# Softmax sums inverted by GpSimd as a power, with additions, norm sums, weight loads and the next x moved, in a cross-attention and ternary feed-forward kernel

### What is the reference?

```python
def attention(x, context, ...):          # x here is the layer norm of the input
    img_ctx, txt_ctx = context[:, :257], context[:, 257:]
    q = rms_norm(x @ q_w + q_b, nq_s).reshape(B, S, H, D)          # 4, 512, 16, 128
    k_txt = rms_norm(txt_ctx @ k_w + k_b, nkt_s).reshape(B, -1, H, D)
    v_txt = (txt_ctx @ v_w + v_b).reshape(B, -1, H, D)
    out_txt = sdpa(q, k_txt, v_txt)      # softmax(q k^T / sqrt(128)) v
    k_img = rms_norm(img_ctx @ ki_w + ki_b, nki_s).reshape(B, -1, H, D)
    v_img = (img_ctx @ vi_w + vi_b).reshape(B, -1, H, D)
    out_img = sdpa(q, k_img, v_img)
    return (out_txt + out_img).reshape(B, S, 2048) @ o_w + o_b
...
x = x + attention(layernorm(x), ctx, ...)      # x: 4 x 512 x 512
x = x + ffn(layernorm(x), w1, w2, w3)          # ternary weights, 8-bit activations, hidden 1408
```

### What does the change do?

The inverse of each pair of softmax sums is made by GpSimd, as the sum to the power of minus one, and no longer by VectorE's reciprocal. GpSimd adds the output bias to x behind the K tiles of a head and not ahead of its Q tiles, and the load of that x stands behind two weight loads in its queue. The loads of weights in the core are issued by ScalarE, so they go through another DMA queue than the transposes of the probabilities. The next batch's x is loaded in the core (into space of the keys of finished heads), and its layer norm, transposes and splits move from the K part of the head to the end of the core, there between the last four output tiles. The Q norm's sum is taken after the sixth K tile, where it was taken after the second, and the K norm's sum after the first V tile.

```diff
+        minus = sb("minus", [P, 2], F32)
...
-        x_raw = vt_raw[:, 6144:8192].rearrange("p (t n) -> p t n", t=NT)
-        c_raw0 = vt_raw[:, 0:2048].rearrange("p (t n) -> p t n", t=NT)
+        c_rows = [vt_raw[:, 0:2048].rearrange("p (t n) -> p t n", t=NT),
+                  vt_raw[:, 6144:8192].rearrange("p (t n) -> p t n", t=NT)]
 
         def c_raw(b):
-            return x_raw if b else c_raw0
+            return c_rows[min(b, 1)]
+
+        x_kt = head_unit(kt, 0).rearrange("p a (t n) -> p a t n", t=2)
+
+        def x_tile(b, t):
+
+            return x_kt[:, t // 2, t % 2, :] if b else c_rows[1][:, t, :]
+
+        def x_loaded(b):
+
+            return 16 + 32 * b
...
-        x_bank = [bank[5], bank[6], bank[7], bank[4]]
+        c_bank = [bank[5], bank[6], bank[7], bank[4]]
+
+        def x_bank(b, k):
+
+            return bank[k % 3] if b else c_bank[k]
...
+        STATS_SLOT, ROOT_SLOT, XN_SLOT = 66, 69, 71
...
-                sp.dma_start(x_raw, x_view[b]).then_inc(s_xin, 16)
+                if b == 0:
+                    sp.dma_start(c_rows[1], x_view[0]).then_inc(s_xin, 16)
+                else:
+                    for a in range(2):
+                        sp.dma_start(x_kt[:, a], x_view[b][:, 2 * a:2 * a + 2, :]).then_inc(s_xin, 16)
...
-                sp.wait_ge(s_lnm, 8 * b)
-                sp.wait_ge(s_mid, 16 * b)
-                sp.dma_start(xres[:, :, :], x_view[b]).then_inc(s_xres, 16)
                 sp.wait_ge(s_qk, 32 * b + 4)
                 load(WK, 0)
                 sp.wait_ge(s_qk, 32 * b + 8)
                 load(WKI, 0)
-                if b < NB - 1:
-                    sp.wait_ge(s_itr, 8 * b + 8)
-                    sp.wait_ge(s_cmx, b + 1)
-                    load_x_raw(b + 1)
+                sp.wait_ge(s_lnm, 8 * b)
+                sp.wait_ge(s_mid, 16 * b)
+                sp.dma_start(xres[:, :, :], x_view[b]).then_inc(s_xres, 16)
...
                     if u == 0:
-                        sp.wait_ge(s_v, 16 * b + 4)
-                        load(WV, 2)
-                        load(WVI, 2)
                         row(b, 0)
                     if u == 1:
                         row(b, 1)
-                    if u == 3:
-                        sp.wait_ge(s_v, 16 * b + 8)
-                        load(WV, 3)
-                        load(WVI, 3)
                     if u == 7:
                         row(b, 2)
-                    if u == 11:
-                        sp.wait_ge(s_v, 16 * b + 12)
-                        load(WO, 0)
-                        load(WO, 1)
                     if u == 15:
                         row(b, 3)
-                    if u == 27:
-                        sp.wait_ge(s_v, 16 * b + 16)
-                        load(WO, 2)
-                        load(WO, 3)
-                    if u == 44 and b < NB - 1:
-                        sp.wait_ge(s_op, 16 * b + 4)
-                        load(WQ, 0)
-                    if u == 60 and b < NB - 1:
-                        sp.wait_ge(s_op, 16 * b + 8)
-                        load(WQ, 1)
+                    if u == 36 and b < NB - 1:
+                        sp.wait_ge(s_smm, NU * b + 16)
+                        load_x_raw(b + 1)
...
+            pool.memset(minus[:, :], -1.0).then_inc(s_identb, 1)
...
-                if b:
-                    add_bias(b)
...
+                else:
+                    add_bias(b)
...
+                        pool.wait_ge(s_exp, n + 1)
+                        pool.wait_ge(s_identb, 4)
+                        pool.tensor_tensor(srec[:, n % 8, :], ssum[:, n % 8, :], minus[:, :], ALU.pow)\
+                            .then_inc(s_rec, 1)
                         pool.wait_ge(s_rec, n + 1)
...
-                    if j == 3:
+                    if j == 7:
                         act.wait_ge(s_ssr, 2 * b + 1)
                         act.activation(rq[:, 1, :], rq[:, 0, :], ACT.Sqrt).then_inc(s_sqn, 1)
-                    if j == 6 and b < NB - 1:
-                        layernorm_root(b + 1)
-                    if j == 12 and b < NB - 1:
-                        x_high(b + 1)
...
+            def load(w, c):
+
+                j, _ = PLACE[w, c]
+                act.dma_start(ws[:, j], w_split[w, c].rearrange("p a (k n) -> p a k n", k=NK)).then_inc(s_wl[j], 16)
+
+            def weights(b, s):
+
+                if s == 3:
+                    if b == 0:
+                        for t in range(6):
+                            act.wait_ge(s_wst[t], 16 * [e[2] for e in SPLITS].count(t))
+                    act.wait_ge(s_v, 16 * b + 4)
+                    load(WV, 2)
+                    load(WVI, 2)
+                if s == 10:
+                    act.wait_ge(s_v, 16 * b + 8)
+                    load(WV, 3)
+                    load(WVI, 3)
+                if s == 17:
+                    act.wait_ge(s_v, 16 * b + 12)
+                    load(WO, 0)
+                    load(WO, 1)
+                if s == 33:
+                    act.wait_ge(s_v, 16 * b + 16)
+                    load(WO, 2)
+                    load(WO, 3)
+                if s == 50 and b < NB - 1:
+                    act.wait_ge(s_op, 16 * b + 4)
+                    load(WQ, 0)
+                if s == 66 and b < NB - 1:
+                    act.wait_ge(s_op, 16 * b + 8)
+                    load(WQ, 1)
...
+                    weights(b, s)
...
+                    if b < NB - 1 and s == ROOT_SLOT:
+                        layernorm_root(b + 1)
                     if b == NB - 1 and s == FFN_SLOT:
                         ffn_start()
+                if b < NB - 1:
+                    x_high(b + 1)
...
-                    if j == 2:
+                    if j == 6:
                         q_norm_sum(b)
-                    if j == 4 and b < NB - 1:
-                        layernorm_statistics(b + 1)
-                    if j == 5:
+                    if j == 9:
                         q_norm(b)
-                    if j == 8 and b < NB - 1:
-                        layernorm(b + 1)
-                    if j == 13 and b < NB - 1:
-                        x_low(b + 1)
...
-                    u = s - LAG_REC
-                    if 0 <= u < NU:
-                        n = NU * b + u
-                        dve.wait_ge(s_exp, n + 1)
-                        dve.reciprocal(srec[:, n % 8, :], ssum[:, n % 8, :]).then_inc(s_rec, 1)
...
+                    if b < NB - 1 and s == STATS_SLOT:
+                        layernorm_statistics(b + 1)
+                        dve.wait_ge(s_rlo, 4 * b + 4)
+                        step(dve.memset(acc_q[:, :], 0.0))
+                    if b < NB - 1 and s == XN_SLOT:
+                        layernorm(b + 1)
                     if b == NB - 1 and s == FFN_SLOT + 1:
                         ffn_start()
-                if b < NB - 1:
-                    dve.wait_ge(s_rlo, 4 * b + 4)
-                    step(dve.memset(acc_q[:, :], 0.0))
                 for i in range(NT):
                     job_read(b, ("o", NC - 1, i))
+                    if b < NB - 1 and i == 1:
+                        x_low(b + 1, (0, 1, 2))
+                    if b < NB - 1 and i == 2:
+                        x_low(b + 1, (3,))
...
-            def transpose_x(b):
+            def transpose_x(b, ks=range(NK)):
 
                 pe.wait_ge(s_xn, 4 * b + 4)
-                for k in range(NK):
+                for k in ks:
+                    if b and k == 3:
+                        pe.wait_ge(s_ilo, 8 * b + 1)
...
-                    if j == 1:
+                    if j == 5:
                         pe.wait_ge(s_acc, 32 * b + 16)
                         for t in range(NT):
                             mm = pe.matmul(bank[4][:, t:t + 1], acc_q[:, t * P:(t + 1) * P], ones[:, 0:1],
                                            start=True, stop=True)
                         mm.then_inc(s_ssq, 1)
-                    if j == 10 and b < NB - 1:
-                        pe.wait_ge(s_ssr, 2 * b + 1)
-                        transpose_x(b + 1)
+
+            def k_norm_sum(b):
                 pe.wait_ge(s_acc, 32 * b + 32)
-                if b < NB - 1:
-                    pe.wait_ge(s_ilo, 8 * b + 12)
-                else:
-                    pe.wait_ge(s_ssr, 2 * b + 1)
+                pe.wait_ge(s_ssr, 2 * b + 1)
...
+                    if job[2] == 0:
+                        k_norm_sum(b)
...
+                    if b < NB - 1 and i == 1:
+                        wait(pe, s_raw, NU * (b + 1))
+                        transpose_x(b + 1, (0, 1, 2))
+                    if b < NB - 1 and i == 2:
+                        transpose_x(b + 1, (3,))
```

More of the change, by code:

```diff
@@ L538, in first_head @@
                 load_raw(WV, 2)
-                load_x_raw(1)
                 store_split(5)
@@ L568, in first_head @@
                 sp.dma_start(xres[:, :, :], x_view[0]).then_inc(s_xres, 16)
-                for t in range(6):
```

(34 more changed lines are left out.)

### What did one profiled run look like?

One profiled execution on the slowest core, in us unless ns is written; L12 is line 12 of the kernel. 1 busy time (PEld: TensorE's weight loads), 2 busy tenths in 40 slices (PEclk: granted clock), 3 DMA queues, 4 the chain that ended last, 5 costly groups with the idle time before them and its releaser, 6 DMA issues.

```text
span 1512.7 us, 22481 instructions
## 1 busy us (share of the span) xinstructions
PE 1254.2 (83%) x6431; PEld 631.2 (42%) x6447; DVE 1131.0 (75%) x2997; ACT 907.5 (60%) x2048; POOL 498.6 (33%) x1002
## 2 busy tenths in 40 slices
PE   2866449999987888899887899999788988978886
PEld 1344313434444743333346533344366433434443
DVE  4888666899537578997276689892576889958886
ACT  4468755777245556775274567761654777727775
POOL 0221102545332224453132144540321444524542
PEclk9978769999998999999988999999789999998999
DMA  9366666777663638787816477788254777761001
GB/s 354 120 223 253 227 253 167 169 168 146 158 206 83 229 142 206 169 149 135 268 57 216 167 189 168 143 153 234 82 162 170 188 164 168 132 241 43 28 28 42
DMA packets 343376, 249.60 MB, mean 165 GB/s; under 512 B 290625, under 2 KB 307649, under 8 KB 328162
## 3 DMA queue, kind: packets, MB, share of 16 engines
q1 hardware_dynamic: 343000, 248.22, 59.1%
q10 hardware_dynamic: 266, 0.08, 0.0%
HBM read 138.91 MB, written 36.86 MB: 116 GB/s over the span
## 4 chain that ended last, share of the span: by engine, by line
DVE 27%; PE 16%; issue 15%; DMA 12%; ACT 9%; POOL 5%; SPq 1%; DVEq 0%; POOLq 0%; ACTq 0%
DMA pt<-wide 8%; DVE wide L1553 5%; PE psum L1710 5%; PE psum L1712 5%; PE psum L1711 5%; ACT buf L1019 4%; DVE buf L1537 3%; POOL snmax L779 3%; DMA x_mid<-xres 2%; DVE acc_q L1356 2%; DVE qt L1654 2%; DVE qt L1625 1%; PE psum L1923 1%; DVE qt L1652 1%; DMA xres<-in_x_dram 1%
## 5 line engine op out<-in xcount | busy, mean ns | idle before, releaser
L1019 ACT ACTIVATE buf<-buf,snmax 128x257 f32<-128x257 f32 (+1 forms) x512 | 254.6, 499 | 102.6 <-POOL snmax L779 102.5
L1710 PE MATMUL psum<-xc,ws 128*128 128x255 f16 (+2 forms) x768 | 251.5, 327 | 67.3 <-ACT buf L896 43.7
L1711 PE MATMUL psum<-xc,ws 128*128 128x255 f16 (+2 forms) x768 | 250.6, 326 | 0.0
L1712 PE MATMUL psum<-xc,ws 128*128 128x255 f16 (+2 forms) x768 | 250.1, 326 | 0.0
L1537 DVE CUSTOM_DVE_ANT_0 buf<-psum,rob,rq 128x257 f32<-128x257 f32 (+1 forms) x512 | 225.0, 477 | 1.8 <-PE psum L1712 1.8
L1553 DVE SCALAR_TENSOR_TENSOR wide<-buf,srp,wide 128x257 f16<-128x257 f32 (+1 forms) x512 | 222.6, 478 | 0.0
L789 POOL TENSOR_SCALAR wide<-buf,srec 128x255 f16<-128x255 f32 x256 | 138.3, 540 | 102.7 <-DMA pt<-wide 81.7
L779 POOL TENSOR_SCALAR snmax<-smax 128x2 f32<-128x2 f32 x256 | 83.9, 328 | 265.8 <-DVE smax L1537 263.7
L1028 ACT ACTIVATE wide<-buf,srp 128x257 f16<-128x257 f32 x256 | 128.0, 500 | 55.6 <-DMA pt<-wide 55.5
L1710 PEld LDWEIGHTS psum<-xc,ws 128*128 128x128 f16 x768 | 79.3, 103 | 115.2 <-issue 80.6
L1353 DVE TENSOR_TENSOR qt<-buf,qt 128x512 f16<-128x512 f32 x64 | 48.3, 755 | 95.3 <-POOL qt L732 95.1
(11 more groups left out here) (265 smaller groups left out, 2714.8 us busy)
## 6 DMA issues: line engine op xcount, KB each, us to landing
ws<-w_split SPq DMA_DIRECT2D x80, 1024.0 KB, 6.2
w_split<-ws SPq DMA_DIRECT2D x16, 1024.0 KB, 5.0
w_split<-pt SPq DMA_DIRECT2D x8, 1024.0 KB, 10.4
vt<-in_L_ffn_w_dram SPq DMA_DIRECT2D x8, 704.0 KB, 9.6
ffn_t<-vt SPq DMA_DIRECT2D x3, 1408.0 KB, 7.0
vt<-in_x_dram SPq DMA_DIRECT2D x4, 1024.0 KB, 5.4
qt<-in_L_xattn_q_w_dram SPq DMA_DIRECT2D x8, 512.0 KB, 9.7
vt<-in_ctx_dram SPq DMA_DIRECT2D x4, 1024.0 KB, 5.9
```

What stands on the lines that cost most here:

```text
L1019: e = act.activation(buf[:, n % 8, c0:c1], buf[:, n % 8, c0:c1], ACT.Exp, bias=snmax[:, n % 8, k:k + 1], accum_out=ssum[:, n % 8, k:k + 1])
L1710: pe.matmul(dst, lh, rh, start=first, stop=False)
L1711: pe.matmul(dst, lh, rl, start=False, stop=False)
L1712: return pe.matmul(dst, ll, rh, start=False, stop=last)
```

### How long did it take before?

| what | value |
|---|---|
| median of 3 runs | 1516.28 us (1513.57 to 1521.03) |
| profiled execution, its own time | 1514.56 us |
| span of the profile | 1512.7 us |
| TensorE busy | 1254.2 us (83%) |
| VectorE busy | 1131.0 us (75%) |
| ScalarE busy | 907.5 us (60%) |
| GpSimd busy | 498.6 us (33%) |
| chain that ended last | VectorE 27%, TensorE 16%, issue 15%, DMA 12%, ScalarE 9%, GpSimd 5% |

### What was predicted before the run?

The prediction saw different limits by stretch: GpSimd's wait ahead of the Q tiles, TensorE capping the core. Gains of 54 + 21 - 9 + 20 = 86 us, some lost to the next limit, gave 1436 us, between 1395 and 1495.

### Did it help?

Slower: a run takes 1.4% more time than it did.

The changed kernel takes 1534.86 us (median of 4 runs, 1533.57 to 1536.72) where the kernel before took 1514.92 us beside it: a ratio of 1.0137, 95% interval 1.0116 to 1.0158. It is slower, by some 20 us; the forecast was 1436 us.

A forecast was written before the change was run, and what follows sets the result against it.

The forecast's parts named there:

- the second DMA queue: Core: weight loads leave the queue of the probability transposes, counted as a gain within 20 us for four cores.
- 5 us saved in each core: Four cores: TensorE, idle 13.1 us of 161, caps the gain; 5 us taken in each, 20 us.
- The power: Core, GpSimd: price in no row; up to about 1 us would fit in GpSimd's idle time.
- The 10.4 us a batch that VectorE loses: Core: VectorE drops one reciprocal of 0.162 us for each of 64 units, 10.4 us in a batch.
- The way to the other side: Core: a 2 us power overfills GpSimd, some 50 us in each core, 1650 us; slower had chance 0.13.
- The bias addition: Top of head: moved behind the K tiles, its 21.6 us wait leaves batches 1 to 3; 18 us net each, 54.
- The next x: K stretch: norm, transposes and splits leave, 7 us back three times, 21 us; cores' ends take 9 us back.
- the sum: Whole kernel: 54 + 21 - 9 + 20 = 86 us gained, some of it lost to the next limit.

### Why was the prediction wrong?

**The main cause: the second DMA queue.** The forecast took it for a gain that the core's weight loads leave the queue of the probability transposes; it counted that among 5 us saved in each core. This is the step that failed. The four cores took 74 us more (703.3 for 629.3). With only those loads taken back to SyncE, the changed kernel fell from 1534.9 to 1484.8 us; the loads given to ScalarE alone made the kernel before 35 us slower (1549.3 for 1514.4). Beside a pair of 1 MB loads three transposes now landed after 13.8, 12.8 and 10.1 us, where in one queue two landed after 8.6 and 7.4 us and an undisturbed one takes 3.0. GpSimd and ScalarE write the next probabilities only when the transpose of four units back has landed, and VectorE stands behind them. With the same loads in one queue but started as late as ScalarE started them the time was 1481.5 us, so it is the queue and not the moment. Nor is it ScalarE's time: it stands idle at none of its 38 issues. The Trainium skill (DMA: Bandwidth & Descriptors, Issuing engines are not separate DMA queues) says that transfers from all engines share the same 16 DMA engines and that a second issuer saves only issue time. The trace agrees that the engines are shared: over 13 us around a pair of loads the two queues together had 95.7% of the engines' time and moved 2.67 MB, the one queue 94.9% and 3.28 MB. That the second queue can cost 35 to 50 us is what the runs add. The same page of the Trainium skill (Queues, rings and completion order) has each DMA engine take turns between queues packet by packet. By that rule big packets would win over small ones. In those 13 us the loads made 268 packets for 1.97 MB, the transposes 2804 for 0.70 MB. No run here shows the turns themselves, so why the transposes land late beside the other queue stays unproven. Loads cut in quarters of 256 KB still cost 21 us more from ScalarE than from SyncE, though not all of that need be the queue's.

**The power.** Its price was in no row; the bound of about 1 us that GpSimd's idle time could hold was borne out. It took 0.80 us, and the kernel before with the power alone took 1518.2 us for 1515.5, a difference that cannot be told from none. The 10.4 us a batch that VectorE loses were not gained either: two successive units take 4.35 us with the power and 4.22 us without (medians over the starts of VectorE's scaling), and the chain of waits now runs through GpSimd, whose four operations follow each other in order. Over 128 pairs these 0.13 us would make some 16 us; measured were 11 us beside the second queue (1523.6 us with the reciprocal back), 5.6 us with loads in quarters (1451.4 and 1445.8) and nothing with whole loads in one queue (1484.8 and 1484.6). Why it differs so stays open.

**The way to the other side.** The forecast's strongest way to a slower kernel was a power of 2 us that GpSimd has no room for. The mechanism is real: with loads in quarters and each power run twice the kernel took 1574.5 us for 1451.4. It was not what made this change slower.

**The bias addition.** The forecast was that the wait ahead of the Q tiles goes, 18 us net for each of three heads, 54 us. That wait fell by 57.9 us in three heads, but the making of the Q tiles took 15.0 us longer, since four tiles no longer stand ready when it begins. Moved alone, the addition gave 28 us (1486.2 us); of the rest, 8.0 us came back between the last K tile and the first scores, where the additions now stand, and 4.2 us in the K stretches (the making of the K tiles). The mechanism was right, the term about half its size.

**The next x.** The forecast was 21 us back in the K stretches and 9 us paid at the cores' ends, since the norm and splits of the next x move from the one to the other. With the loads and the reciprocal put back, so that all moves are left, the kernel took 1484.6 us, and with the bias addition alone 1486.2: almost nothing net. In the traces the K stretches are 13.2 us shorter than with the addition alone (15.0 us with loads in quarters), and 6.7 us are paid at the cores' ends (6.5), near the forecast. The units of the cores, where the forecast had nothing, take 2.9 us more (9.2). The K stretches gave so little because another wait took the place of the ones removed. In the third batch of the kernel before TensorE waited there 6.7 us for the Q norm's sum and 2.8 us for the normed x; both are gone from the changed kernel, but TensorE waits 11.5 us for a weight chunk issued behind the transpose of the ternary weights. In the kernel with loads in quarters, that chunk put ahead gave 28.6 us (1417.3 for 1445.8); in the kernel before the same edit gave nothing.

**What was left of the sum.** Without the second queue the change is worth 31 us where 86 were forecast. In the cores, where 20 us were to be saved, it then still loses 25 (654.6 us for 629.3).

### What carries over to other kernels?

In this kernel a stream of small DMA transposes, each of which other engines wait for, and a stream of large loads did best in one queue, with the loads cut so that one piece fits between two transposes: that gave 39 us over whole loads in the same queue, and moving the whole loads to another engine's queue lost 35 to 50. Before counting an engine's idle time as a gain, look for the next wait in the same stretch, and ask what stands ahead of that one in its queue; an edit worth 28.6 us there was worth nothing while an earlier wait covered it. An engine's share of the chain of waits tells who comes last, not what is won by relieving it: GpSimd had 30% of the chain with the loads back in one queue, and taking its power away then gained nothing (1484.8 and 1484.6 us).

### What was not expected of the hardware?

A power of 128x2 elements takes GpSimd 0.80 us, 0.705 us right behind another, where a scaling of the same shape takes it 0.275 us in the kernel before and 0.19 us behind the power. A DMA transpose of the ternary weights holds SyncE's queue for 6.66 us before the next load is issued. Two 1 MB loads that share the DMA engines with transposes of another queue took 5.1 and 13.3 us, and 5.2 and 8.1 us in the transposes' own.
